# A fused attention and feed-forward block: the last key projections move between the first scores, and the tiles of each batch are finished in another order

## The chip, the cores and the metric

One core of a Trainium2 chip runs the whole block in one launch. The metric is the device time in microseconds (us) of one execution; before the change it is 468.28 us, the median of three runs (467.86 to 469.2).

## The reference, cut to what matters

The input x is 2 batches of 512 tokens, each 512 wide. Every operation is in float32.

```python
x = x + _layernorm(attention(_layernorm(x)))      # 32 heads of 16, causal softmax
x = x + _layernorm(ffn(_layernorm(x)))            # layernorm without gain or bias
# ffn: hidden = silu(bit(x, gate_w)) * bit(x, up_w); out = bit(hidden, down_w)
# bit(x, w): thr = mean(|w|) * 0.7; wq = sign(w) * (|w| > thr); x @ (wq * scale).T
# gate_w, up_w: 2048 x 512; down_w: 512 x 2048
```

## The kernel before, in words

The kernel has two blocks with a barrier of all engines between them. Inside a block each engine runs its own list of instructions in order; semaphores tie the lists together. PE is TensorE, DVE VectorE, ACT ScalarE, POOL GpSimd, and SP issues every DMA, in order.

**Projections.** PE works through 24 units of twelve matmuls (L542, L545): "v" units, one for each of 8 tiles of 128 tokens, and "q" and "k" units, one for each 128 rows of the weight (c) and each batch (b). The order is v0 to v3, four q of batch 0, v4 to v7, four q of batch 1, four k of batch 0, four k of batch 1. Units rotate through four PSUM banks (`proj`), which are the first two of the three `pair_ps` pairs that the scores use later. After a q or k unit ACT writes a half-precision part (L699, `parts`), DVE the full value (L838, `full`), POOL the low part (L446), and SP stores both parts to DRAM (L367, L368). `parts` has four buffers, so ACT waits for the store of four units before. The k weights need a high copy by ACT (L654) and four low parts by POOL (L417, `w_low`) over the place of the q weights. Into the same stretch fall the sums of absolute values of the three ternary weights (`abs_sum`, twelve chunks on ACT, L666), their thresholds (L770 to L773), the integer scale factors (`unit_of`), and the ternary gate weights on DVE (L779 and L784).

**Attention.** SP loads queries and keys of a group of 4 heads of one batch from DRAM (`load_operands`, four DMAs a group, four slots, before in `w_sb`). There are 16 groups. Step n computes the scores of group n (six pieces, `scores`, L573 and L581) whose maxima DVE takes (L884), turns the maxima (L634), which come back to the operands by a small DMA (L392), computes the shifted scores of group n-2 (L595) for the exponential on ACT (L725), clears later keys on POOL (L474), and multiplies with the values of group n-3 (L617) into the bank `o_ps`. Scores wait for a free pair, so the second and third piece of step 0 wait for the last units' `full`.

**Second block, its start.** For each of the 8 token tiles, PE turns the attention output (L1012) and projects it (L1021); DVE adds the bias (L1221), takes the statistics, and, in stages of two tiles, one reciprocal root (L126 to L133) for the new pair of tiles and the pair before; ACT normalises (L1125); DVE adds x (L1229) and takes statistics again; ACT normalises (L1134) and makes the high part (L1139), POOL the low part (L1354, `x2_low`), PE turns both (L1034), and ACT or DVE copies them (L1119, L1211). POOL also makes the first ternary up and down weights (L1326 to L1329); the down weight stands in its list between `x2_low` 1 and 2.

**Feed-forward.** For each batch 16 steps k: PE gate and up (L1084, eight matmuls each), then down of step k-1 (L1061, eight matmuls, high and low part over four tiles). ACT silu (L1164), DVE product (L1295), ACT high part (L1170), DVE low part (L1298). In batch 0 DVE also makes two ternary weights a step (L1248, L1254), and at k = 1 it runs the whole last stage of statistics. POOL prepares these weights (L1342, L1348). At the end of a batch DVE scales four tiles (L1267), takes statistics (L1273), ACT normalises (L1180), DVE adds (L1284), SP stores (L1390).

## Time and profile before

| what | us |
|---|---|
| median of three runs | 468.28 |
| profiled execution, its own time | 468.19 |
| span of the profiled execution, first to last instruction | 466.5 |
| busy in the span: PE / DVE / ACT / POOL | 413.1 / 296.8 / 224.1 / 167.8 |
| mean granted TensorE clock | 0.955 of full |

A row of the timeline gives start, duration, engine, line, operation, output and inputs, shapes and the number of instructions merged; in square brackets stands how long the engine had been idle and whose signal ended it. A row of windows gives, for a stretch, its length, the busy time and count of each engine, the granted clock and the DMA share.

### The profile page before, as it was taken

How to read it: one execution, taken by the hardware profiler on the slowest of the kernel's cores; microseconds unless marked ns; L12 is line 12 of the kernel's file. 1: busy time of each engine (PE TensorE's matmuls, PEld its weight loads, DVE VectorE, ACT ScalarE, POOL GpSimd, SP SyncE). 2: the span in 40 equal slices, each digit the busy share in tenths (PEclk: the TensorE clock that was granted, in tenths of full speed). 3: DMA queues.
4: the chain of work that ended last, by engine and by line, in shares of the span. 5: the costliest groups of instructions: out<-in, count | busy, mean ns of one | idle time of the engine just before them, and what ended most of it. 6: DMA issues, size and time to landing. Idle time of an engine off the chain costs nothing.

```text
span 466.5 us, 7508 instructions
## 1 busy us (share of the span) xinstructions
PE 413.1 (89%) x2874; PEld 231.3 (50%) x2874; DVE 296.8 (64%) x536; ACT 224.1 (48%) x285; POOL 167.8 (36%) x181
## 2 busy tenths in 40 slices
PE   0899979878999999998699869899999999999980
PEld 0677858633444444443354435455555545555550
DVE  5785795297898989894128978765454582232246
...
GB/s 267 404 420 309 292 67 128 207 107 70 36 71 38 69 38 70 37 37 11 306 286 10 0 46 91 89 92 91 22 0 0 1 83 9 0 1 0 2 0 90
DMA packets 32724, 45.47 MB, mean 97 GB/s; under 512 B 4272, under 2 KB 24752, under 8 KB 30768
## 3 DMA queue, kind: packets, MB, share of 16 engines
...
q8 instruction: 23, 0.38, 0.4%
...
## 4 chain that ended last, share of the span: by engine, by line
PE 36%; DVE 10%; ACT 2%; issue 1%; POOL 1%; POOLq 0%; DVEq 0%
PE down_ps L1061 11%; PE gate_ps L1084 11%; PE up_ps L1084 10%; PE down_ps L1021 3%; DVE stats L1273 1%; DVE hid L1295 1%; DVE hidL L1298 1%; ACT hidH L1170 1%; DVE stats L1232 1%; DVE home L1229 1%; DVE rtmp L132 1%; PE gate_ps L1012 1%; DVE home L1284 1%; DVE rtmp L131 1%; DVE rstd L133 1%
## 5 line engine op out<-in xcount | busy, mean ns | idle before, releaser
L884 DVE TENSOR_REDUCE mx<-pair 128x4 f32<-128x512 f32 (+2 forms) x96 | 97.1, 1044 | 12.7 <-PE pair L581 12.1
L725 ACT ACTIVATE raw<-pair,scale_e 128x1024 f32<-128x1024 f32 x80 | 88.7, 1114 | 29.1 <-PE pair L595 28.9
L474 POOL TENSOR_SCALAR_AFFINE_SELECT raw<-raw 128x512 f32<-128x512 f32 x64 | 39.8, 634 | 86.0 <-ACT raw L725 86.0
L1084 PE MATMUL gate_ps<-x2T,gate_t 128*128 128x512 f16 x256 | 62.5, 388 | 1.9 <-ACT x2T L1119 1.9
L1295 DVE SCALAR_TENSOR_TENSOR hid<-up_ps,us_n,silu 128x512 f32<-128x512 f32 x32 | 24.0, 751 | 61.8 <-PE up_ps L1084 61.8
L1084 PE MATMUL up_ps<-x2T,up_t 128*128 128x512 f16 x256 | 60.7, 380 | 0.0
L1061 PE MATMUL down_ps<-w_sb,hidH 128*128 128x512 f32 x128 | 56.3, 440 | 2.9 <-DVE hidL L1298 2.9
L617 PE MATMUL o_ps<-raw,above 128*32 128x256 f32 (+2 forms) x640 | 47.9, 393 | 4.5 <-POOL raw L474 4.3
L1170 ACT ACTIVATE hidH<-hid 128x512 fp32r<-128x512 f32 x32 | 20.2, 632 | 65.1 <-DVE hid L1295 65.1
L1061 PE MATMUL down_ps<-w_sb,hidL 128*128 128x512 f32 x128 | 51.0, 398 | 0.0
L1164 ACT ACTIVATE silu<-gate_ps,gs_n 128x512 f32<-128x512 f32 x32 | 21.9, 685 | 57.4 <-PE gate_ps L1084 57.4
L545 PE MATMUL pair<-xT,w_sb 128*128 128x512 f32 x192 | 45.6, 393 | 1.1 <-POOL w_sb L417 1.1
L573 PE MATMUL pair<-w_sb 48*128 48x128 f16 (+3 forms) x256 | 37.3, 331 | 4.9 <-DVE full L838 3.0
L1084 PEld LDWEIGHTS up_ps<-x2T,up_t 128*128 128x128 f16 x256 | 25.2, 98 | 30.6 <-issue 0.8
L1084 PEld LDWEIGHTS gate_ps<-x2T,gate_t 128*128 128x128 f16 x256 | 23.0, 99 | 34.3 <-issue 9.6
L545 PEld LDWEIGHTS pair<-xT,w_sb 128*128 128x128 f32 x192 | 35.5, 188 | 8.7 <-POOL w_sb L417 1.5
L1298 DVE TENSOR_TENSOR hidL<-hid,hidH 128x512 fp32r<-128x512 f32 x32 | 22.4, 701 | 22.3 <-ACT hidH L1170 22.3
L595 PE MATMUL pair<-w_sb 50*128 50x512 f16 (+3 forms) x256 | 32.7, 313 | 1.8 <-DMA w_sb<-nm 1.4
L581 PE MATMUL pair<-later_keys,diag 64*128 64x128 f16 (+1 forms) x384 | 33.3, 254 | 0.0
L446 POOL TENSOR_TENSOR parts<-full,parts 128x512 f16<-128x512 f32 x16 | 23.6, 1485 | 23.9 <-DVE full L838 23.7
L1061 PEld LDWEIGHTS down_ps<-w_sb,hidH 128*128 128x128 f32 x128 | 24.1, 188 | 12.0 <-DVE hidL L1298 2.2
L1021 PE MATMUL down_ps<-home,v_sb 128*128 128x512 f32 x64 | 29.8, 609 | 0.0
(126 smaller groups left out, 561.3 us busy)
## 6 DMA issues: line engine op xcount, KB each, us to landing
...
```

The lines of the kernel that those rows point to most:

```text
L474: pool.affine_select(out=tri, in_=tri, compare_op=ALU.is_ge, fill=0.0, base=0, pattern=[[0, GH], [1, P]], channel_multiplier=-1).then_inc( ...
L545: mm = pe.matmul(proj[n % 4][:, :], w_sb[:, slot, wp, k, c * P:(c + 1) * P], xT[:, xp, k, b * L:(b + 1) * L], start=first, stop=last)
L573: pe.matmul(bank[:, a, i * w:(i + 1) * w], qs(s)[rows, j, r * P:w], ks(s)[rows, j, 0:w], start=i == 0, stop=False, skip_group_check=True)
L581: mm = pe.matmul(tri, diag[rows, e, :], later_keys[rows, e, 0:n, :], start=False, stop=e == 1, skip_group_check=True)
L595: mm = pe.matmul(bank[:, a, c:c + L - k * P], ks(s)[rows, j, k * P:(k + 1) * P], qs(s)[rows, j, k * P:L], start=True, stop=True, skip_grou ...
L617: mm = pe.matmul(o_ps[2 * HD * h:2 * HD * (h + 1), q0 * P:q1 * P], vals[:, g % 2, k, h, :], turned_probs(g, k, h)[:, (q0 - k) * P:(q1 - k) ...
L725: act.activation(probs[:, g % 2, u, :, :], bank_of("exp", g, u)[:, :, :], ACT.Exp, scale=scale_e[:, 0:1]).then_inc(a_exp, 1)
L884: dve.tensor_reduce(maxima[:, :, pairs[0]:pairs[-1] + 1, r], bank_of("max", n, u)[:, :, 0:len(pairs) * w].rearrange("p a (j t) -> p a j t" ...
L1021: mm = pe.matmul(y_ps[t % LT][:, :], attnT[:, t % 2, k, :], wo_sb[:, k, :], start=k == 0, stop=k == KT - 1)
L1061: mm = pe.matmul(y_ps[t][:, :], part[:, a, t * P:(t + 1) * P], down_t[:, ht, :], start=first and p == 0, stop=last and p == 1)
L1084: mm = pe.matmul(banks[a][:, :], w[:, kt, bass.ds(ht * P, P)], x2T[:, part, kt, b * L:(b + 1) * L], start=kt == 0 and part == 0, stop=kt = ...
L1295: dve.scalar_tensor_tensor(out=hid[:, a, :], in0=u_ps[a][:, :], scalar=us_n[:, bass.ds(ht, 1)], in1=silu[:, a, :], op0=ALU.mult, op1=ALU.m ...
```

## The change

Units: the q units of batch 0 are split around v4 to v7, then k of batch 0, q of batch 1, k of batch 1. The last four (k of batch 1, n = 20 to 23) leave the projection loop: they run inside attention steps 0 and 1, after score pieces 2 and 5, one after another in `o_ps`. The operand slots move from `w_sb` to `home[:, 2:4]`, where x is loaded again later. `proj_bank` gives the bank of a unit.

```diff
+            def operands_as(dtype):
+                return home[:, 2:4, :].bitcast(dtype).rearrange("p a c -> p (a c)").rearrange(
+                    "p (s o j t) -> p s o j t", s=SLOTS, o=2, j=PAIRS)
...
             units = []
             for b in range(B):
                 units += [("v", b * LT + t, b) for t in range(LT)]
-                units += [("q", c, b) for c in range(KT)]
-            units += [("k", c, b) for b in range(B) for c in range(KT)]
+                units += [("q", c, 0) for c in (2 * b, 2 * b + 1)]
+            for b in range(B):
+                units += [("q", c, b) for c in range(KT) if b]
+                units += [("k", c, b) for c in range(KT)]
...
+            EARLY = N - KT
+            UNIT_AT = {(0, 2): EARLY, (0, 5): EARLY + 1, (1, 2): EARLY + 2, (1, 5): EARLY + 3}
...
-            buffer_of = {"v": 0, "q": 1, "k": 2, 0: 3, 1: 4, 2: 5, 3: 6, 4: 7, 5: 8, 6: 9, 7: 0, 8: 1, 9: 7, 10: 8, 11: 9}
+            buffer_of = {"v": 0, "q": 1, "k": 2, 0: 3, 1: 4, 2: 5, 3: 6, 4: 7, 5: 8, 6: 9, 7: 0, 8: 1, 9: 9, 10: 0, 11: 2}
...
-                    pe.wait_ge(s_full, NQK - 2 * (-1 - i))
+                    pe.wait_ge(s_full, NQK - KT - 2 * (-1 - i))
...
+            def proj_bank(n):
+                return proj[n % 4] if n < EARLY else o_ps[:, :]
```

SP: stores and loads in a new order; x is loaded again only after the last shifted scores.

```diff
+                for n in range(EARLY):
+                    if n == FIRST_K + 1:
+                        sp.wait_ge(s_asum, 7)
+                        load_raw(9)
+                        sp.wait_ge(s_wL, 2 * KT)
+                        sp.wait_ge(s_sq, 3)
+                        load_raw(11)
+                        sp.wait_ge(a_kones, 2 * SLOTS)
+                    if n == FIRST_K + 3:
+                        sp.wait_ge(s_asum, 8)
+                        load_raw(10)
+                    if units[n][0] != "v":
+                        store(n)
+                    if n in (FIRST_K + 1, FIRST_K + 3):
+                        c = (n - FIRST_K) // 2
+                        wait_stored(units.index(("q", c, 0)))
+                        wait_stored(FIRST_K + c)
+                        load_operands(sp, 2 * c)
+                        load_operands(sp, 2 * c + 1)
+                store(EARLY)
+                store(EARLY + 1)
...
-                    if 2 <= n < NG:
+                    if n == SLOTS:
+                        wait_stored(FIRST_K + 2)
+                        wait_stored(FIRST_K + 3)
+                    if n == NG // B:
+                        for i in range(EARLY, N):
+                            wait_stored(i)
+                    if SLOTS <= n < NG:
...
+                    if n == 2:
+                        store(EARLY + 2)
+                        store(EARLY + 3)
...
+                sp.wait_ge(a_s2, FS * NG)
```

POOL: all key ones ahead, the four low parts of the k weights in one go.

```diff
+                def key_ones():
...
+                    pool.wait_ge(s_asum, 6)
+                    pool.wait_ge(s_low, 2)
+                    for s in range(SLOTS):
+                        for a in range(2):
+                            pool.memset(operand_pairs[HALF * a + HALF // 2:HALF * (a + 1), s, 1, :, :],
+                                        SHIFT_UNIT_PAIR).then_inc(a_kones, 1)
+                    pool.wait_ge(a_kones, 2 * SLOTS)
...
+                    if n == LAST_V:
+                        key_ones()
...
-                            if n == LAST_V + 1 + max(k - 1, 0):
+                            if n == LAST_V + 1:
...
-                    if n in (FIRST_K, FIRST_K + 1):
-                        pool.wait_ge(s_proj, FIRST_K)
-                        pool.wait_ge(s_low, unit_place[n] + 1)
```

PE: `project(n)` is the old body of the loop over units, with other waits.

```diff
+                def project(n):
...
-                        pe.wait_ge(s_wL, KT * ("qk".index(kind) + 1))
+                        if n != FIRST_K:
+                            pe.wait_ge(s_wL, KT * ("qk".index(kind) + 1))
+                        else:
+                            pe.wait_ge(s_wH, 2)
...
+                    if n >= EARLY:
+                        if n > EARLY:
+                            pe.wait_ge(s_full, unit_place[n - 1] + 1)
...
+                            if n == FIRST_K and wp == 1:
+                                pe.wait_ge(s_wL, KT + k + 1)
...
+                for n in range(EARLY):
...
+                    project(n)
...
-                    if n == 12:
+                    if n == 10:
                         square_sum(1)
-                    if n in (8, 14, 22):
-                        threshold_sum((8, 14, 22).index(n))
+                    if n in (8, 15):
+                        threshold_sum((8, 15).index(n))
...
+                        if g == 0:
+                            pe.wait_ge(s_full, NQK)
...
+                        if (n, u) in UNIT_AT:
+                            project(UNIT_AT[n, u])
+                        if n == 1 and u == 0:
+                            threshold_sum(2)
```

ACT (first two pieces; `high(n)` is the old L699 step) and DVE (`unit_done(n)` is the old L831 and L838 step):

```diff
-                    if n in (6, 7, 8, 9):
+                    if n in (6, 7, 8):
...
-                    if n == 10:
+                    if n == LAST_V:
                         square_sums(1)
-                        abs_sum(7)
-                    if n == LAST_V:
                         w_high(1)
-                    if n in (13, 15, 17, 19):
-                        abs_sum((13, 15, 17, 19).index(n) + 8)
-                act.wait_ge(s_asum, 3 * CH)
+                    if n in (11, 13, 14, 17):
+                        abs_sum((11, 13, 14, 17).index(n) + 6)
...
+                        if (n, u) in ((0, 1), (0, 4)):
+                            abs_sum(10 + u // 4)
+                        if n == 2 and u == 0:
+                            act.wait_ge(s_asum, 3 * CH)
+                        if (n, u) in UNIT_AT:
+                            high(UNIT_AT[n, u])
...
-                        for t in range(LT, TT):
-                            normed(t)
+                        normed(4)
+                        normed(5)
+                        unit_of(0)
                     if n == 3:
-                        unit_of(0)
+                        normed(6)
+                        normed(7)
...
+                    if n == 9:
+                        bound_part(1)
...
-                        bound_part(1)
-                    if n == 13:
                         unit_of(1)
-                    if n == 15:
+                    if n == 16:
                         threshold(1)
-                    if n == 23:
-                        threshold(2)
...
+                        if (n, u) in UNIT_AT:
+                            unit_done(UNIT_AT[n, u])
+                        if n == 1 and u == 0:
+                            threshold(2)
```

Second block: stages of other tiles (`NEW` new tiles, `OLD` tiles whose x is added). In batch 1 the down matmuls of the last three steps run at the end, tile by tile; the high and low parts of the last two have buffers of their own. `ds_n` is now made in place, and the raw rings have five buffers instead of six.

```diff
+            NEW = ((0, 1), (2, 3), (), (4, 5, 6, 7), ())
+            OLD = ((), (0, 1), (2, 3), (), (4, 5, 6, 7))
...
-            RD = 6
+            RD = 5
...
+            LATE = 3
+            lateH = sb("lateH", [P, LATE - 1, L], F32R, ph)
+            lateL = sb("lateL", [P, LATE - 1, L], F32R, ph)
...
+                def down_late(b):
+                    for t in range(LT):
+                        for i in range(LATE):
+                            ht = HT - LATE + i
+                            if t == 0:
+                                pe.wait_ge(f_hl, b * HT + ht + 1)
+                            for p, part in enumerate((hidH, hidL) if i == 0 else (lateH, lateL)):
+                                mm = pe.matmul(y_ps[t][:, :], part[:, 1 if i == 0 else i - 1, t * P:(t + 1) * P], down_t[:, ht, :],
+                                               start=False, stop=i == LATE - 1 and p == 1)
+                        mm.then_inc(f_y, 1)
...
+                    if b == B - 1 and k == HT - 1:
+                        down(b, b * HT + HT - LATE - 1, HT - LATE - 1, (HT - LATE - 1) % 2, False, False)
+                    elif b == B - 1 and k == HT:
+                        down_late(b)
+                    elif k != 0 and not (b == B - 1 and k >= HT - LATE):
                         down(b, n - 1, HT - 1 if ht is None else ht - 1, 1 - a, k == 1, k == HT)
```

Second block, ACT, DVE, POOL and SP (`add_bias`, `measure_y`, `add_x`, `measure_x`, `aggregates`, `roots` are the parts of the old `norms`):

```diff
+                norm_x(1, 0, 1)
                 copy_attnT(LT + 3)
-                norm_x(1)
+                norm_x(1, 1, 2)
+                norm_x(2, 0, 1)
                 copy_x2T(0)
-                norm_x(2)
-                norm_y(2)
+                norm_x(2, 1, 2)
...
+                        if late(b, ht) and ht > HT - LATE:
+                            act.activation(lateH[:, ht - HT + LATE - 1, :], hid[:, a, :], ACT.Copy).then_inc(f_hh, 1)
...
+                    if b == 0 and k == 4:
+                        norm_y(3)
+                    if b == 0 and k in (10, 11):
+                        norm_x(4, 2 * k - 20, 2 * k - 18)
...
+                norm(1, (0, 1))
+                for t in (2, 3):
+                    act.wait_ge(f_oS, t - 1)
+                    act.activation(xr[:, LT + t, :], xr[:, LT + t, :], ACT.Identity, bias=nmrF[:, LT + t:LT + t + 1]).then_inc(f_oA, 1)
...
+                for p in range(3):
+                    for t in NEW[p]:
+                        add_bias(t)
+                    measure_y(p)
+                    add_x(p)
+                    measure_x(p)
+                    aggregates(p)
+                    roots(p)
+                for t in NEW[3]:
+                    add_bias(t)
+                copy_x2T(1)
...
+                def scale_and_measure(b):
+                    for t in range(LT):
+                        dve.wait_ge(f_y, b * LT + t + 1)
+                        wait(dve, f_o, (b - 1) * LT + t + 1)
+                        dve.tensor_tensor(y1[:, t, :], y_ps[t][:, :], ds_n[:, :], ALU.mult).then_inc(f_ys, 1)
+                        if t >= 1:
+                            mark(dve.bn_aggr(mvF[:, b * LT + t - 1, :], statsF[:, b * LT + t - 1, :]))
+                        dve.wait_ge(f_ys, b * LT + t + 1)
+                        link(dve.bn_stats(statsF[:, b * LT + t, :], y1[:, t, :]))
+                    link(dve.bn_aggr(mvF[:, b * LT + LT - 1, :], statsF[:, b * LT + LT - 1, :]))
+                    ts = slice(b * LT, (b + 1) * LT)
+                    rstd_of(mvF[:, ts, 1], mvF[:, ts, 0], rstdF[:, ts], nmrF[:, ts], rtmp, f_r)
...
+                def finish(b):
+                    for t in (2, 3):
+                        i = b * LT + t
+                        dve.scalar_tensor_tensor(out=xr[:, i, :], in0=y1[:, t, :], scalar=rstdF[:, i:i + 1], in1=xr[:, i, :],
+                                                 op0=ALU.mult, op1=ALU.add).then_inc(f_oS, 1)
+                    dve.wait_ge(f_n, b * LT + 2)
+                    dve.tensor_tensor(xr[:, b * LT + 1, :], xr[:, b * LT + 1, :], y1[:, 1, :], ALU.add).then_inc(f_oV, 1)
...
                     if b == 0 and k == 1:
-                        norms(STAGES - 1)
+                        measure_y(3)
+                        aggregates(3)
+                    if b == 0 and k == 3:
+                        roots(3)
+                    if b == 0 and k == 5:
+                        add_x(4)
+                    if b == 0 and k == 7:
+                        measure_x(4)
+                        aggregates(4)
+                    if b == 0 and k == 9:
+                        roots(4)
...
-                    if h == 2:
+                    if h == HT - 2:
                         x2_low(4)
                         x2_low(5)
...
+                pool.wait_ge(f_n, LT + 1)
+                pool.tensor_tensor(xr[:, LT, :], xr[:, LT, :], y1[:, 0, :], ALU.add).then_inc(f_oP, 1)
...
-                for t in range(TT):
-                    sp.wait_ge(f_o, t + 1)
+                for t, ready, count in [(t, f_o, t + 1) for t in range(LT)] + [(6, f_oA, 1), (4, f_oP, 1), (7, f_oA, 2), (5, f_oV, 1)]:
+                    sp.wait_ge(ready, count)
```

## Rows read from the trace of the kernel before

**Rows 1.** Windows by stage: length, busy PE, PEld, DVE, ACT, POOL, clock, DMA share, GB/s.

```profile
90.40:104.57 14.17, 9.05 (x83) 3.96 (x83) 11.06 (x16) 1.04 (x2) 2.05 (x2) 0.60 0.45 145
104.57:112.76 8.19, 7.05 (x57) 2.99 (x59) 6.90 (x8) 5.47 (x6) 1.45 (x3) 0.50 0.19 52
112.76:121.98 9.22, 9.11 (x103) 3.69 (x100) 6.53 (x8) 6.03 (x8) 3.44 (x7) 0.77 0.15 44
199.00:206.63 7.63, 7.41 (x103) 3.31 (x101) 6.87 (x10) 6.09 (x7) 2.84 (x6) 1.00 0.13 38
273.67:366.29 92.62, 89.82 (x416) 50.01 (x417) 56.12 (x101) 30.82 (x45) 51.39 (x33) 0.98 0.17 49
```

**Rows 2.** Timeline of PE over the projections and the first scores.

```profile
36.22 0.63 PE L502 MATMUL pair<-identf,v_sb 128*128 128x128 f32 x4 [0.97 <-DVE xT L765]
...
63.80 0.36 PE L517 MATMUL misc<-asum,ones 128*128 128x4 f32 x2 [1.95 <-issue]
...
68.14 19.35 PE L545 MATMUL pair<-xT,w_sb 128*128 128x512 f32 x84 [1.12 <-POOL w_sb L417]
...
94.27 0.61 PE L573 MATMUL pair<-w_sb 48*128 48x512 f16 x2 [3.02 <-DVE full L838]
```

**Rows 3.** Timeline of POOL at the low parts of the k weights.

```profile
55.70 2.56 POOL L417 TENSOR_TENSOR w_sb<-raw,w_sb 128x512 fp32r<-128x512 f32 x2 [10.46 <-ACT w_sb L654]
...
64.75 3.34 POOL L417 TENSOR_TENSOR w_sb<-raw,w_sb 128x512 fp32r<-128x512 f32 x1
```

**Rows 4.** Timeline of DVE beside the second of these.

```profile
64.41 2.54 DVE L784 SCALAR_TENSOR_TENSOR gate_t<-home,nthr,above 128x2048 f16<-128x2048 f32 x1
```

**Rows 5.** The tile `parts`: its stores' time to landing.

```profile
DMA to landing us min/median/max: 2.1/2.2/3.9
```

**Rows 6.** Timeline of ACT and DVE at the last key unit.

```profile
92.59 0.78 ACT L699 ACTIVATE parts<-pair,bias,unit 128x512 f16<-128x512 f32 x1 [4.28 <-DMA k_parts<-parts]
...
93.40 0.81 DVE L838 TENSOR_SCALAR full<-pair,unit,bias 128x512 f32<-128x512 f32 x1 [4.25 <-ACT parts L699]
```

**Rows 7.** Costliest groups of the page: the maxima of the scores.

```profile
L884 DVE TENSOR_REDUCE mx<-pair 128x4 f32<-128x512 f32 (+2 forms) x96 | 97.1, 1044 | 12.7 <-PE pair L581 12.1
```

**Rows 8.** Timeline of PE at the start of the second block.

```profile
232.94 1.86 PE L1012 MATMUL gate_ps<-identf,home 128*128 128x128 f32 x8 [1.50 <-POOL ident L1318]
...
239.06 0.60 PE L1012 MATMUL gate_ps<-identf,home 128*128 128x128 f32 x4
...
270.16 0.67 PE L1034 MATMUL gate_ps<-ident,xh 128*128 128x128 f16 x8 [2.75 <-POOL xh L1354]
...
273.67 3.60 PE L1084 MATMUL gate_ps<-x2T,gate_t 128*128 128x512 f16 x8 [1.12 <-ACT x2T L1119]
```

**Rows 9.** Timeline of POOL there.

```profile
267.32 1.17 POOL L1329 TENSOR_TENSOR w_sb<-below,w_sb 128x512 fp32r<-128x512 bf16 x1
268.94 1.15 POOL L1354 TENSOR_TENSOR xh<-v_sb,xh 128x512 f16<-128x512 f32 x1 [0.46 <-ACT xh L1139]
```

**Rows 10.** Timeline of PE in the feed-forward of batch 0 and where batch 1 starts.

```profile
294.92 0.47 PE L1061 MATMUL down_ps<-w_sb,hidH 128*128 128x512 f32 x1 [1.67 <-DVE hidL L1298]
...
364.84 0.62 PE L1034 MATMUL up_ps<-ident,xh 128*128 128x128 f16 x8 [0.30 <-POOL xh L1354]
...
366.29 1.89 PE L1084 MATMUL gate_ps<-x2T,gate_t 128*128 128x512 f16 x8 [0.83 <-ACT x2T L1119]
```

**Rows 11.** Timeline of all engines at the end.

```profile
451.67 0.50 PE L1061 MATMUL down_ps<-w_sb,hidH 128*128 128x512 f32 x1 [0.35 <-DVE hidL L1298]
...
452.44 2.48 DVE L1267 TENSOR_TENSOR v_sb<-down_ps,ds_n 128x512 f32<-128x512 f32 x4 [0.83 <-PE down_ps L1061]
...
454.85 2.46 DVE L1273 BATCH_NORM_STATS2 stats<-v_sb 128x6 f32<-128x512 f32 x4
...
460.34 2.93 ACT L1180 ACTIVATE v_sb<-v_sb,nmr,rstd 128x512 f32<-128x512 f32 x4 [9.45 <-DVE nmr L1207]
...
461.91 2.44 SPq L1390 DMA_DIRECT2D out<-home  x4
```

181 lines of the change are left out of this document (89 added, 92 removed).

## The prediction

> **What bounds the kernel now.** I read the windows by stage first, then the timeline of PE with the reason of each wait, then the engine behind each reason. Outside the fills PE is the bound: a steady attention step holds 7.41 us of PE in 7.63 and the feed-forward of batch 0 89.8 in 92.6 [rows 1]. What a reordering can win is the time in which PE waits or runs slowly. There are five such places: the projections' waits of 0.97, 1.95 and 1.12 us and 3.02 at the third score piece [rows 2]; attention steps 0 to 3, up to 121.98, where the granted clock is 0.60, 0.50 and 0.77, that is mostly 1.2 GHz instead of 2.4 [rows 1]; the start of the second block; 1.67 us at the down of step 2 [rows 10]; and the end, from 451.67 [rows 11]. The span is 466.5 us and the profiled execution 468.19, so 1.7 lie outside; its time is 0.1 from the median of 468.28, and I subtract from 468.2.
>
> **Projections, up to the third score piece.** Seven units take 19.35 us, 2.76 each [rows 2]. Four units leave the path ahead of it: 11.06. `unit_of(0)` now stands before two of the normalisations, ACT gets its first high part about 1.5 earlier, and the 0.97 wait for x goes; I take all of it. The 1.95 wait was for `unit_of(1)`, which PE itself no longer needs so early: gone. The 1.12 wait for a low part is replaced. The first k unit now starts at n = 12, near 53.29 - 0.97 = 52.3 (before, unit 12 began where three v units end, at 53.3). `w_high(1)` waits for unit 9, about two units earlier, at 46.7, and takes 1.9, so POOL starts the four low parts at 48.6. Two take 2.56 undisturbed, one took 3.34 [rows 3] because DVE ran a ternary of 2.54 over it [rows 4]. Between 48.6 and 57 stand on DVE two `above` and one ternary. Bounds: four at 1.28 are done at 53.7, before PE asks for them (no wait); four at 3.34 end at 62, a wait of 6.5. I walk the list: two by 51.6, the third behind the ternary at 54.8, the fourth behind an `above` at 56.9, which PE would want at 55.0: a wait of 1.9. Then unit 19 ends at 52.3 + 1.9 + 8 x 2.76 = 76.3 and the first two pieces at 76.9.
>
> The third piece still waits for `full` of the last unit ahead of it. Before, that was late since ACT waited 4.28 for a store [rows 6]. SP now issues three chunk loads, eight operand loads and the store of unit 14, and again eight after unit 15. ACT's high part of unit 19 needs the store of unit 15. POOL's low parts queue behind DVE's ternaries, so I have that store issued near 74.7; a landing takes 2.1 to 3.9 [rows 5], more here, because a chunk of 1 MB is ahead: 78. Plus 0.78 and 0.81 [rows 6] and the hand-overs: 79.8. The piece moves from 94.27 to 79.8: **-14.5**.
>
> Here a rule can be weighed. The Trainium skill, "SBUF — State Buffer", section "SBUF: two separate sides", says that a DVE operation with two SBUF inputs and a GpSimd one exclude each other for the whole instruction. By that rule the trace agrees: 3.34 beside 1.28. Without such a lock the low parts would cost 1.28 each and the sum would be 1.9 lower.
>
> **The fill, steps 0 and 1.** From the third piece to the scores of step 2 it was 104.57 - 94.27 = 10.3. Now: piece 0.4, unit 20 2.76, high 0.8, `full` 0.85: `full` of 20 at 84.6. Unit 21 waits for it (one bank): +4.4, 89.0. Behind this `full` wait on DVE the first maximum of step 1 (0.7) and threshold 2 (0.55), and PE's turn of the maxima waits for both; with the turn and one piece 1.95, so unit 22 starts at 90.95, `full` at 95.4. Unit 23 runs 95.4 to 98.1, then the scores of step 2. DVE's twelve maxima, 1.01 each [rows 7], fall in the same time. That is 18.3 instead of 10.3: **+8.0**. Bounds: PE's own work at full speed is 11.06 + 12 x 0.38 = 15.6 (+5.3); at half speed the units alone add 11 (+19).
>
> **Steps 2 and 3.** They took 8.19 and 9.22 at clock 0.50 and 0.77 [rows 1]. If the units keep the clock up, step 2 is bound by its six maxima and the negated maxima, 6.4 plus hand-overs, 6.8; step 3 is a steady one of 7.63 plus 0.3: **-2.7**. If not, 0.
>
> **A dip of the clock.** PE has twice been granted half after a short wait: after 1.50 us idle the first turns took 1.86 for eight where four take 0.6 with the overhang, and after 2.75 and 1.12 the first gate took 3.60 instead of 1.89 [rows 8, 10]. Each cost about 2.0 in all. In the fill there is an idle stretch of about 2 us before the turn of the maxima. After 1.67 idle in a busy stretch nothing fell [rows 10]. I take one dip: **+2.0** (0 to 2.7).
>
> Together attention starts its fourth step 7.2 earlier.
>
> **The x load** goes from about 221 to after the last shifted scores at 225. It is needed by `add_x` near 253, so it costs nothing; if its cover went, 2 MB would take some 7 us.
>
> **Start of the second block.** DVE no longer ties tiles 2 and 3 to the new tiles 4 and 5: without two bias additions and two statistics (2.4) and a wait, the root is ready near 264 instead of 267.4. But POOL's list has the first down weight between low parts 1 and 2, and that ends at 268.5; before, low part 2 started at 268.94 with 0.46 idle [rows 9]. So 0.46 to 0.6 of the 3.5 come through: **-0.6**. The cold gate (3.60) stays.
>
> **Feed-forward, batch 0.** The last stage's statistics at k = 1 made PE wait 1.67 [rows 10]. Now DVE gets pieces of 2.9, 2.6, 2.5, 2.9 and 2.6 us at k = 1, 3, 5, 7, 9, beside 2.8 of its own in a step of 5.4 (92.62 for sixteen steps and the turns [rows 1]), with 3 us of slack between a product and the down that uses it: **-1.7**. ACT's 3.0 at k = 4 and two times 2.9 fit as well. At the turn to batch 1 the low parts of tiles 6 and 7 are there, the 0.30 wait and a bit of the copies go [rows 10]: **-0.5**.
>
> **The end.** PE's matmuls are the same number in another order; the wait of 0.35 goes [rows 11], since twelve matmuls now stand between the last up and the first use of its hidden part. Scaling and statistics of tiles 0 to 2 fall under PE's work. After the last matmul (453.5) it was 6.8 to the start of ACT at 460.34; now one scale, one statistics, one aggregate and thirteen small operations, 0.65 + 0.65 + 0.2 + 2.6 = 4.1: -2.7. Behind it SP issued its first store at 461.91, 1.6 after, and four at 0.61 each [rows 11]. Now the first tile in SP's order has passed three ACT operations of 0.73, 2.3 after. That is +0.7. End: **-2.3**. Bounds: -3.0 to -1.0.
>
> **Sum.** -14.5 + 8.0 - 2.7 + 2.0 - 0.6 - 1.7 - 0.5 - 2.3 = -12.3, so 468.2 - 12.3 = **455.9 us**.
>
> **Rivals.**
> No dip, and the store of unit 15 in time: without the 2.0 and some 1.0 of the wait, 452.9. For it: 1.67 of idle did not lower the clock. Against: the fill has several gaps behind each other.
>
> Queues: SP's operand loads and chunks delay the stores, or POOL's low parts fall behind DVE. The 4.28 wait [rows 6] is such a case, and the operand loads are now ahead of more units. It costs 2 to 4: 459.
>
> New stalls in the feed-forward: DVE's pieces stand behind two ternaries, and POOL's operations stretch them. If the five places cost 0.3 each, 457.5. The 1.67 of before came from 6.3 us in one step, so I hold it unlikely.
>
> Slower: PE enters the fill at 1.2 GHz, after the wait for the last `full`, and stays there. Then the four units cost 5.5 each, +11.1, and steps 2 and 3 give nothing back, +2.7; instead of the one dip that is 453.9 + 13.8 = 467.7. It is slower once a second further step runs at 9.2 instead of 7.6; with three, 472.5. For it: from 94 on PE kept half the clock for 23 us although it was 3.9 of 4 us busy at times, and after 3.02 idle. Against: ahead of the fill PE is busy throughout, and each unit is 2.76 us without a gap. The Trainium skill, "TensorE: Matmul & The Clock Gate", section "HAM oscillation — how this bites in real kernels", has the same mechanism: idle stretches between bursts let each burst start slow. By that rule this case would be the likeliest if every gap counted; the trace agrees only in part, with its 1.67 that cost nothing.
>
> **How the numbers follow.** Forecast 0.45 (its own range 454.5 to 457.3), no dip 0.22, queues 0.18, new stalls 0.07, slow clock with a time near before 0.03, slower 0.05. The range of 452.3 to 460 takes in the first four. A difference under 0.3% (1.4 us) cannot be told from none here. Faster 0.92, same 0.03, slower 0.05.
>
> **What would show it.** PE's third score piece near 80 and step 2 near 98 to 100; the granted clock in 77 to 100 mostly at 1.0, with one dip; low parts of k of over 2 us where a ternary runs; the first gate about 8 earlier than 273.67; no wait of PE at the down of step 2; ACT's last normalisation about 13 us earlier than 460.34. I am wrong if the clock is half through steps 0 to 3, if ACT waits for stores longer than 2 us, or if the second block starts more than 1 us better than by the shift.

## The result: 463.06 us, less than half of the gain that was forecast

The changed kernel takes 463.06 us (median of four, 461.34 to 465.72) against 468.41 for the kernel before (467.86 to 469.2) in the same comparison: ratio 0.9876, 95% interval 0.9836 to 0.9917. That is 5.4 us (1.2%) faster; 12.3 were forecast, and 463.06 lies outside the range of 452.3 to 460. Its profiled execution took 463.89 with a span of 462.2, where before had 466.5: 4.3 less. I set the readings below against that span.

Page of the profile after, busy tenths of TensorE (PE) and granted clock in 40 slices of 11.6 us:

```profile
PE   1999996788999999999789959999999999999990
PEclk9999999787999999999989979999999999999997
```

The clock is lower in the slices from 81 to 116 us, and again in 231 to 243 (the start of the second block) and 266 to 277 (its first gate). Windows by stage (columns as in [rows 1]): wait for the third score piece, fill (steps 0 and 1), steps 2 and 3, feed-forward of batch 0.

```profile
75.70:82.88 7.18, 0.87 (x16) 0.53 (x16) 1.68 (x3) 3.13 (x5) 2.07 (x2) 0.80 1.07 367
82.88:105.67 22.79, 19.81 (x117) 13.72 (x118) 14.47 (x19) 5.47 (x8) 4.63 (x4) 0.84 0.33 110
105.67:122.25 16.58, 14.72 (x159) 6.09 (x160) 12.31 (x15) 12.23 (x14) 6.94 (x11) 0.79 0.20 62
273.74:364.24 90.50, 89.67 (x417) 50.18 (x418) 59.72 (x110) 32.19 (x47) 50.31 (x32) 0.98 0.19 56
```

Before, step 4 of attention began at 121.98 (end of the third window of [rows 1]); now it begins at 122.25. The first block took four units out of the projections and got nothing for it. What was won lies in the feed-forward (90.50 instead of the last window of [rows 1], 92.62) and after it.

Timeline of PE in the first block, the rows that answer to [rows 2]:

```profile
75.73 0.29 PE L628 MATMUL pair<-home 48*128 48x128 f16 x4
...
82.88 0.61 PE L628 MATMUL pair<-home 48*128 48x512 f16 x2 [6.31 <-DVE full L910]
83.63 4.48 PE L591 MATMUL o_ps<-xT,w_sb 128*128 128x512 f32 x12
89.92 3.00 PE L591 MATMUL o_ps<-xT,w_sb 128*128 128x512 f32 x12 [0.70 <-DVE full L910]
95.68 0.28 PE L695 MATMUL misc<-identf,mx 128*16 128x128 f32 x1 [1.57 <-DVE nthr L843]
96.32 4.61 PE L591 MATMUL o_ps<-xT,w_sb 128*128 128x512 f32 x12
102.74 3.00 PE L591 MATMUL o_ps<-xT,w_sb 128*128 128x512 f32 x12 [0.70 <-DVE full L910]
```

PE reaches the scores at 75.73, then waits 6.31 us. The four `x12` rows are units 20 to 23. Units 20 and 22, each behind a longer wait, take 4.48 and 4.61 us; 21 and 23, each behind 0.70, take 3.00.

The 6.31 comes from ScalarE (ACT), whose high parts wait for the stores of earlier units to land (to set beside [rows 6]):

```profile
73.70 0.78 ACT L761 ACTIVATE parts<-pair,bias,unit 128x512 f16<-128x512 f32 x1 [5.25 <-DMA k_parts<-parts]
...
77.69 0.78 ACT L761 ACTIVATE parts<-pair,bias,unit 128x512 f16<-128x512 f32 x1 [1.32 <-DMA k_parts<-parts]
81.20 0.78 ACT L761 ACTIVATE parts<-pair,bias,unit 128x512 f16<-128x512 f32 x1 [2.73 <-DMA k_parts<-parts]
```

Queue of SP in that time: behind the store at 63.50 come two chunks of 1 MB, the next store, eight operand loads, and only at 71.01 another store.

```profile
63.50 0.47 SPq L374 DMA_DIRECT2D k_parts<-parts  x1
64.01 0.45 SPq L344 DMA_DIRECT2D home<-in_downT  x1
64.56 0.39 SPq L344 DMA_DIRECT2D raw<-in_downT  x1
...
70.40 0.56 SPq L112 DMA_DIRECT2D home<-k_parts  x1
71.01 0.44 SPq L373 DMA_DIRECT2D k_parts<-parts  x1
...
72.02 0.46 SPq L344 DMA_DIRECT2D raw<-in_downT  x1
```

A third chunk follows at 72.02, just ahead of the store of unit 15 (72.53). The DMA engines are busy throughout (share 1.07, 367 GB/s in the first window above).

Start of the second block and end, the rows that answer to [rows 8] and [rows 11]:

```profile
269.80 0.62 PE L1134 MATMUL gate_ps<-ident,xh 128*128 128x128 f16 x8 [2.75 <-POOL xh L1529]
271.59 1.04 PE L1134 MATMUL gate_ps<-ident,xh 128*128 128x128 f16 x8 [1.16 <-POOL xh L1529]
273.74 3.60 PE L1195 MATMUL gate_ps<-x2T,gate_t 128*128 128x512 f16 x8 [1.11 <-ACT x2T L1235]
...
364.24 1.89 PE L1195 MATMUL gate_ps<-x2T,gate_t 128*128 128x512 f16 x8 [0.83 <-ACT x2T L1235]
...
450.69 0.40 PE L1175 MATMUL down_ps<-w_sb,lateL 128*128 128x512 f32 x1
...
455.55 1.52 ACT L1302 ACTIVATE v_sb<-v_sb,nmr,rstd 128x512 f32<-128x512 f32 x2 [10.48 <-DVE nmr L1333]
...
457.70 1.79 SPq L1567 DMA_DIRECT2D out<-home  x4
```

The start is where it was, with the same 3.60 us gate. From the last turn of attention to the first gate it took 42.83 us, 42.88 before. DVE's root let ACT begin 0.84 us earlier, but ACT's own list now holds a copy between the normalisations of tiles 2 and 3. Timeline of ACT before, then after:

```profile
267.39 0.81 ACT L1134 ACTIVATE v_sb<-home,nmr,rstd 128x512 f32<-128x512 f32 x1 [2.87 <-DVE nmr L1239]
...
268.77 0.80 ACT L1134 ACTIVATE v_sb<-home,nmr,rstd 128x512 f32<-128x512 f32 x1
```

```profile
266.55 0.81 ACT L1252 ACTIVATE v_sb<-home,nmr,rstd 128x512 f32<-128x512 f32 x1 [3.50 <-DVE nmr L1370]
...
267.94 1.00 ACT L1235 ACTIVATE x2T<-up_ps 128x1024 f16<-128x1024 f16 x1
268.84 0.80 ACT L1252 ACTIVATE v_sb<-home,nmr,rstd 128x512 f32<-128x512 f32 x1
```

Tile 3 follows tile 2 after 2.29 us instead of 1.38, which is 0.91 more, and the first gate follows tile 3 after 4.90 us in both kernels.

In the rest of the second block PE no longer waits 1.67 us at a down in batch 0 [rows 10]. The first gate of batch 1 begins 2.05 earlier, ACT's last normalisation 4.8 earlier (460.34 in [rows 11]).

### The profile page after: what moved, and what is told of

It is laid out like the page before. It is cut to its first block and busy times, and to the rows that moved or that the text cites. A ratio compares the mean times of both kernels' runs of the same rounds, so it can differ in the third digit from the quotient of the medians.

```text
span 462.2 us, 7519 instructions
## 1 busy us (share of the span) xinstructions
PE 412.1 (89%) x2874; PEld 232.6 (50%) x2874; DVE 297.8 (64%) x535; ACT 223.9 (48%) x285; POOL 171.5 (37%) x182
## 5 line engine op out<-in xcount | busy, mean ns | idle before, releaser
L1161 PE MATMUL down_ps<-w_sb,hidH 128*128 128x512 f32 x116 | 51.2, 442 | 0.9 <-DVE hidL L1463 0.9
L1291 ACT ACTIVATE hidH<-hid 128x512 fp32r<-128x512 f32 x30 | 18.9, 631 | 65.8 <-DVE hid L1456 65.8
L1161 PE MATMUL down_ps<-w_sb,hidL 128*128 128x512 f32 x116 | 46.3, 399 | 0.0
L1548 POOL TENSOR_TENSOR home<-home,v_sb 128x512 f32<-128x512 f32 x1 | 1.5, 1524 | 113.3 <-ACT v_sb L1302 113.3
L496 POOL TENSOR_TENSOR parts<-full,parts 128x512 f16<-128x512 f32 x16 | 27.5, 1729 | 38.2 <-DVE full L910 38.2
L628 PE MATMUL pair<-home 48*128 48x128 f16 (+3 forms) x256 | 34.7, 310 | 6.4 <-DVE full L910 6.3
L591 PE MATMUL pair<-xT,w_sb 128*128 128x512 f32 x144 | 34.2, 393 | 0.1
L650 PE MATMUL pair<-home 50*128 50x512 f16 (+3 forms) x256 | 31.8, 305 | 2.4 <-DVE mx L959 1.6
L636 PE MATMUL pair<-later_keys,diag 64*128 64x128 f16 (+1 forms) x384 | 30.9, 239 | 0.0
L1523 POOL TENSOR_SCALAR d_above<-d_raw,thr 128x512 bf16<-128x512 f32 x15 | 24.2, 1616 | 15.8 <-DVE w_sb L1385 15.8
```

What stands on the lines that cost most here:

```text
L496: pool.tensor_tensor(parts[:, i % PB, 1, :], full[:, i % RB, :], parts[:, i % PB, 0, :], ALU.subtract).then_inc(s_low, 1)
L591: mm = pe.matmul(proj_bank(n), w_sb[:, slot, wp, k, c * P:(c + 1) * P], xT[:, xp, k, b * L:(b + 1) * L], start=first, stop=last)
L628: pe.matmul(bank[:, a, i * w:(i + 1) * w], qs(s)[rows, j, r * P:w], ks(s)[rows, j, 0:w], start=i == 0, stop=False, skip_group_check=True)
L636: mm = pe.matmul(tri, diag[rows, e, :], later_keys[rows, e, 0:n, :], start=False, stop=e == 1, skip_group_check=True)
L650: mm = pe.matmul(bank[:, a, c:c + L - k * P], ks(s)[rows, j, k * P:(k + 1) * P], qs(s)[rows, j, k * P:L], start=True, stop=True, skip_grou ...
L1161: mm = pe.matmul(y_ps[t][:, :], part[:, a, t * P:(t + 1) * P], down_t[:, ht, :], start=first and p == 0, stop=last and p == 1)
```

## The experiments

Each kernel was timed in five rounds against the kernel before on the same chip; the medians of before were 469.17, 469.13, 468.68 and 469.23 in the four comparisons. The comparisons ran on different chips, so kernels of two of them are best set side by side by their ratios. The theory: all of the gain is in the second block, and in the first the stores and the clock ate it.

### Which half

`first_block_only` has the new first block with the old second, `second_block_only` the reverse.

```diff
 # first_block_only: hunks of the first block alone
+            EARLY = N - KT
...
 # second_block_only: hunks of the second block alone
+            LATE = 3
```

> Only the first block (projections and attention) is the new one; the second block is that of before. Theory A (from the two profiles: attention's last turn of the sums ends at 231.4 before and 231.6 after): the first block gains nothing in all, so 468.3, within 1 us of before. Theory B (the new stages at the start of the second block hide a gain of the first, because it waits for x, loaded later): then this kernel, with the old stages, is slower than before by 1 us or more. If the forecast of -7.2 for this part were right and the profiled run a bad one, it would be near 461.

> Only the second block is the new one; the first is that of before, and x is loaded early. Theory A: the whole gain of 4 to 5 us lies here: 468.4 - 4.3 = 464.1, and the spread between executions is as small as that of before (1.3 us), since the spread of the changed kernel (4.4 us) comes from its first block. Theory B (the parts need each other): gain of 2 or less.

`first_block_only` took 469.27 us, ratio 1.0021 (0.9995 to 1.0047); `second_block_only` 464.57, ratio 0.9915 (0.9881 to 0.9948). The first block is worth nothing, and the second (4.6 us) what the whole change is worth within the intervals: theory A. The interval of the first, from twelve runs, leaves at most 0.25 us of gain.

### The wait at the third score piece

```diff
 # filled_wait
+            FILLERS = 22
...
+                        if (n, u) == (0, 2):
+                            for i in range(FILLERS):
+                                pe.matmul(o_ps[:, :], w_sb[:, 0, 0, i % KT, 0:P], xT[:, 0, i % KT, 0:L],
+                                          start=True, stop=True, skip_group_check=True)
 # unit_in_wait
-            UNIT_AT = {(0, 2): EARLY, (0, 5): EARLY + 1, (1, 2): EARLY + 2, (1, 5): EARLY + 3}
+            UNIT_AT = {(0, 1): EARLY, (0, 4): EARLY + 1, (1, 2): EARLY + 2, (1, 5): EARLY + 3}
```

> The changed kernel, with 22 matmuls more of 512 columns between the second and third score piece, whose result is overwritten by unit 20; they take 4.8 us at 2.4 GHz inside a wait of 6.3. Theory clock: the wait of 6.3 us lowered the clock, and unit 20 took 4.48 instead of 2.76; with the wait filled the granted clock stays 1.0 there, unit 20 takes 2.8, and step 2 starts 1.7 earlier; time 461.3 or lower. Theory chain: the start of step 2 is set by the chain unit, high part, full value, next unit, in which the unit's own time counts in full, so it is the same 1.7; but if DVE's maxima set it, nothing comes through and the time stays 463.1. If the fillers delay the third piece (over 6.3 us), 1 to 2 slower.

> The changed kernel with units 20 and 21 one piece earlier: after the second and the fifth piece instead of the third and the sixth, so unit 20 runs while PE would wait for the full value of unit 19. Theory wait: 2.8 to 4.5 us of PE's work leave the path and the clock stays up through the third piece; step 2 starts 3 to 4.5 us earlier and the time is about 459.5. Theory queue: ACT's high part of unit 19 waits for a store until 81.2 and all that follows hangs on that queue (high part of unit 20 behind it, and behind a sum of absolute values), so unit 21 starts only about 2 us earlier: 461.

`filled_wait` took 463.71 us (0.9894, 0.9861 to 0.9927), `unit_in_wait` 464.81 (0.9917, 0.9885 to 0.9949): neither can be told from the changed kernel. Timeline of PE with the wait filled:

```profile
76.60 5.28 PE L684 MATMUL o_ps<-xT,w_sb 128*128 128x512 f32 x22
82.75 0.39 PE L629 MATMUL pair<-home 48*128 48x512 f16 x2 [0.86 <-DVE full L915]
83.18 3.00 PE L592 MATMUL o_ps<-xT,w_sb 128*128 128x512 f32 x12
...
93.75 0.28 PE L700 MATMUL misc<-identf,mx 128*16 128x128 f32 x1 [1.57 <-DVE nthr L848]
94.39 3.01 PE L592 MATMUL o_ps<-xT,w_sb 128*128 128x512 f32 x12
```

Its windows of the fill and of steps 2 and 3:

```profile
82.75:102.15 19.40, 16.43 (x118) 11.41 (x119) 14.47 (x19) 5.47 (x8) 4.65 (x4) 1.00 0.38 128
102.15:120.44 18.29, 15.89 (x159) 6.32 (x158) 12.33 (x15) 12.23 (x14) 6.94 (x11) 0.72 0.18 56
```

All units take 3.0 us, and the fill 19.40 instead of 22.79, so the clock cost 3.4 us there; the other 19.40 is work and hand-overs. That is twice what theory clock expected, because unit 22 ran at full clock too, although the 1.57 wait ahead of it was left as it was. But steps 2 and 3 then ran at a mean clock of 0.72 and took 1.7 us more, and the rest was lost at the end of attention: the last turn stood at 230.94, as in the changed kernel (230.91). In this execution what was gained at one place was lost at two later ones, where the clock was lower. `unit_in_wait` put unit 20 at 76.93, but the third piece came at 83.24: the high part of unit 19 still waited for its store. Its unit 21 began 2.9 us earlier (87.05) but took 4.45 at the lower clock, and step 2 began at 105.38 instead of 105.67. PE's order was not the limit, and the time of neither theory (459.5, 461) came.

### The queue

```diff
 # early_chunks
-                    if n == FIRST_K + 1:
+                    if n == LAST_V + 1:
                         sp.wait_ge(s_asum, 7)
                         load_raw(9)
...
-                    if n == FIRST_K + 3:
+                    if n == FIRST_K + 1:
                         sp.wait_ge(s_asum, 8)
                         load_raw(10)
```

> The kernel after, with the loads of chunks 9 and 11 issued on SP's queue ahead of the store of the k unit before (one store earlier) and chunk 10 two units earlier, so that no chunk is loaded while the operand loads and the last two stores of the projections are under way. Nothing else changes. Theory Q (the high parts of units 17 to 19 wait 5.25, 1.32 and 2.73 us because the stores share SP's one queue and the DMA engines with 2 MB of chunks and the operands): the wait for the store falls under 2 us, the third score piece comes near 80.5 instead of 82.88, and step 2 starts near 103.5; the total may still be the same, because the fourth step's start was not moved by a shorter fill in the run with filled waits. Theory R (the stores are late because SP is itself held by the low parts until 58 us, not by the chunks): the third piece stays at 82.5 or later, and if the chunks now hold SP longer, 84. Time by Q 462.5, by R 463.5 to 465.

It took 461.32 us (458.57 to 465.44), ratio 0.9856 (0.9814 to 0.9897). Timeline of PE, then windows of the fill and of steps 2 and 3:

```profile
79.22 0.39 PE L628 MATMUL pair<-home 48*128 48x512 f16 x2 [1.56 <-DVE full L910]
79.65 3.00 PE L591 MATMUL o_ps<-xT,w_sb 128*128 128x512 f32 x12
```

```profile
79.22:100.18 20.96, 17.98 (x118) 12.56 (x119) 14.46 (x19) 5.48 (x8) 4.83 (x5) 0.92 0.40 129
100.18:116.79 16.61, 14.64 (x159) 6.08 (x159) 12.30 (x15) 12.24 (x14) 6.95 (x11) 0.79 0.20 62
```

The third piece came at 79.22 (forecast for the changed kernel: 79.8), 3.7 us earlier, and ACT's last two high parts waited 0.86 and 0.27 us for stores instead of 1.32 and 2.73. The store of unit 15 was issued at 74.09 and had landed by 77.54: 3.4 us instead of up to 8.1. Chunks 9 and 11 are three stores earlier by this edit, not one as its forecast says, and now stand ahead of q stores; a wait of 3.93 us of ACT for one of those is new, at 66.63, but it does not reach the third piece. Of the seven profiles with the new first block in which the chunks stay where the change put them, the third piece stands at 82.75 to 83.73; of the four with early chunks at 78.77, 79.22, 79.91 and 81.69. So the chunks' place on the queue decides it, by 1 to 5 us. Whether the stores were late for their place in the queue or for the bandwidth that the chunks took beside them was not separated. In this execution step 4 began 5.5 us earlier and the time was 458.57, but that was the lowest of six; the medians differ by 1.7, less than the intervals.

### The start of the second block

```diff
 # down_last (POOL)
-                early_down(0)
                 x2_low(2)
                 x2_low(3)
+                early_down(0)
 # gate_warm (PE)
                     turn_x2(t)
+                    if t == 1:
+                        pe.wait_ge(c_y1, LT + 1)
+                    for i in range((10, 4, 4)[t - 1]):
+                        pe.matmul(y_ps[0][:, :], gate_t[:, 0, 0:P], gate_t[:, 1, 0:D], start=True, stop=True,
+                                  skip_group_check=True)
```

> The kernel after, with GpSimd's first early down weight moved behind the low parts of tiles 2 and 3 at the start of the second block. Nothing else changes. Theory G (in the kernel after, the first gate at 273.74 waits through the low parts 2 and 3, which stand behind that down weight until 268.6): low part 2 starts as soon as ACT has normalised tile 2, near 267.5 (root at 266.52), and the first gate comes 0.8 to 1.2 us earlier, near 272.7; the time is about 462.3. Rival V (what sets the start is DVE's root at 266.52, itself late because its small operations of 0.16 us took 0.54 to 1.0 beside GpSimd): the gate comes less than 0.4 earlier. If the small operations get short without GpSimd's down weight beside them, the root comes near 264.5 to 265 and the gate 2 us earlier or more: then V's cause is shown too.

> The kernel after, with 10, 4 and 4 matmuls of 128x512 (f16, 0.22 us each at full clock, about twice that at half) whose result is not used, put into TensorE's waits between the turned tiles 1, 2 and 3 at the start of the second block, so that the engine is busy before the first gate. Theory C (the first gate takes 3.60 us instead of 1.89, and the turns ahead of it run at half clock, because TensorE idled 2.75 and 1.1 us before): the first gate takes 1.7 to 1.9 us and the up matmuls behind it are full speed, the second step comes about 2.0 us earlier, time about 461.2. Rival D (the fillers themselves delay the turns of tiles 2 and 3, or the granted clock stays low in spite of the work): the gate still takes over 3 us or starts up to 2 us later, time 463 to 465.

`down_last` took 463.79 us (0.9901, 0.9866 to 0.9937): no gain that can be told. Its first gate came at 273.06, 0.7 earlier, theory G's bound missed by a little, since low part 3 waits for ACT. From the last turn of attention (231.14) to this gate it took 41.92 us, 0.9 less than in the changed kernel. The whole of that comes from DVE's root: ACT could begin tile 2 at 265.88 instead of 266.55, and from there to the gate both kernels took 7.2 us. So V has the path right, and part of V's cause is shown: two of the three long operations got short, but the root came at 265.8, not at 264.5 to 265. Timeline of DVE in the changed kernel, then in `down_last`:

```profile
263.30 1.00 DVE L125 SCALAR_TENSOR_TENSOR rstd<-rtmp,rstd 128x2 f32<-128x2 f32 x1
264.34 0.63 DVE L123 TENSOR_TENSOR rtmp<-rstd,rtmp 128x2 f32<-128x2 f32 x1
...
265.98 0.54 DVE L1370 SCALAR_TENSOR_TENSOR nmr<-mv,rstd 128x2 f32<-128x2 f32 x1
```

```profile
263.47 1.00 DVE L125 SCALAR_TENSOR_TENSOR rstd<-rtmp,rstd 128x2 f32<-128x2 f32 x1
264.51 0.16 DVE L123 TENSOR_TENSOR rtmp<-rstd,rtmp 128x2 f32<-128x2 f32 x1
...
265.68 0.16 DVE L1370 SCALAR_TENSOR_TENSOR nmr<-mv,rstd 128x2 f32<-128x2 f32 x1
```

Where GpSimd (POOL) runs nothing beside them, these operations take 0.16 us. Not each one beside it is longer: in the changed kernel five of them, from 265.00 to 265.94, took 0.16 while GpSimd ran from 264.27 to 265.83 and on. The operation of 1.00 us, beside low part 1, is in both kernels.

`gate_warm` took 461.29 us (0.9856, 0.9827 to 0.9885). Timeline of PE:

```profile
275.77 1.03 PE L1152 MATMUL down_ps<-gate_t 128*128 128x512 f16 x4
277.05 1.90 PE L1200 MATMUL gate_ps<-x2T,gate_t 128*128 128x512 f16 x8 [0.25 <-ACT x2T L1240]
```

The gate takes 1.90 instead of 3.60, theory C. In this execution the gate began 3.3 us later than in the changed kernel's: step 4 0.75 later, and the clock lower at the end of attention (0.87 in 226 to 232 us; 1.00 in the changed kernel's 224 to 232). All of it lies ahead of the last turn (234.23 instead of 230.91); from there to the gate it is 42.82 against 42.83, so the fillers do not delay the gate, and rival D is out. Its own time was 465.16, the median of the six 461.29. The median's 1.8 agrees with C's 1.7 to 2.0 but is less than the intervals.

### Everything warm, then both

```diff
 # warm_all: gate_warm, 22 before the third score piece, and
+                        if n == 2 and u >= 1:
+                            pe.wait_ge(s_full, NQK)
+                            fill(o_ps[:, :], 2 if u == 1 else 1)
...
+                        if n == NG + 2 and u == 0:
+                            pe.wait_ge(a_exp, FS * (NG - 1) + 3)
+                            fill(bank_of("exp", NG - 1, 2)[:, 0, :], 4)
...
+                            if g == NG - 1:
+                                fill(bank_of("exp", NG - 1, 2)[:, 0, :], 3)
 # chunks_warm: early_chunks and warm_all, 6 instead of 22, and
+                        if (n, u) == (1, 1):
+                            pe.wait_ge(s_full, unit_place[EARLY + 1] + 1)
+                            fill(o_ps[:, :], 6)
 # chunks_warm_down_last: chunks_warm and down_last
 # chunks_gate_warm: early_chunks and gate_warm
```

> The kernel after, with matmuls whose result is not used in every longer wait of TensorE: 22 before the third score piece, 7 of them in attention step 2, 4 before the last group's products and 3 before its last turn, and 10, 4 and 4 at the start of the second block. Theory W (what the first block lost is the granted clock: with the engine kept busy there too, steps 2 and 3 run at 1.0 and the shorter fill comes through): step 2 starts near 102, step 4 near 118.5 instead of 122.25, the last turns 3 us earlier than 230.91, and with the first gate at 1.9 us the time is 457 to 459. Rival S (steps 2 and 3 are bound by DVE's six maxima and by hand-overs, and fillers only take their place): step 4 at 120 to 122, the time 461 to 463, of which the gate is all of the gain. If the clock falls even though TensorE is busy 9 tenths, the window of steps 2 and 3 has PEclk under 0.8 beside PE over 8 of 10, and neither wait nor filler decides.

> The run with early chunks and the run with all fillers together: chunk loads 9, 11 and 10 ahead on SP's queue; matmuls whose result is not used before the third score piece (6 instead of 22, since the wait there is 1.56 us now), before the first turn of the maxima (6, new: there PE waited 1.57 for the negated threshold, and unit 22 behind it ran at half clock), in step 2, before the last products and the last turn, and at the start of the second block. Theory W (queue and clock are two separate losses, and both are in the first block): third piece near 79.5, units 20 to 23 all in 3.0 us, step 2 near 98.8, step 4 near 114.5 to 115.5 instead of 122.25, first gate near 264.5 to 265.5; time 451 to 453.5. Rival S (the shorter fill lets the clock fall somewhere later, as it did in the run with the filled wait): some later stretch has a mean granted clock under 0.9 and the time is 455 to 458.

> The same, with GpSimd's first early down weight behind the low parts of tiles 2 and 3. In the run with that alone DVE's root was 0.8 us earlier and low part 2 came 1.2 earlier, but the first gate only 0.7, since low part 3 waits for ACT. With the engine kept busy there, theory G: 0.5 to 0.9 us less than the run beside it, if its fillers (10 before tile 2) do not now delay tile 2's turn; rival: nothing, since the fillers fill 2.33 us and the wait is now shorter than that, and since the first down weight comes 3.5 us later.

> Early chunks and the fillers at the start of the second block alone. Against the run with early chunks it shows the cold gate (about -2.0: time 459.3), against chunks_warm what the fillers in the first block are worth: by theory W 6 to 7 us of it (two of the four units at half clock 3.1, steps 2 and 3 3.5). By rival S the two are within 3 us.

| kernel | median us (lowest, highest) | ratio (95%) |
|---|---|---|
| warm_all | 458.10 (457.08, 459.87) | 0.9773 (0.9750, 0.9797) |
| chunks_gate_warm | 457.90 (456.02, 462.05) | 0.9779 (0.9730, 0.9829) |
| chunks_warm | 453.43 (452.23, 455.54) | 0.9677 (0.9638, 0.9715) |
| chunks_warm_down_last | 453.19 (452.21, 454.27) | 0.9668 (0.9633, 0.9704) |

Page of `chunks_warm`, the clock, and its windows of the fill and of steps 2 and 3:

```profile
PEclk9999999999999999999999999999999999999997
```

```profile
81.69:101.48 19.79, 17.85 (x124) 12.47 (x125) 14.56 (x19) 5.48 (x8) 4.75 (x5) 1.00 0.36 123
101.48:116.75 15.27, 14.02 (x166) 6.42 (x166) 12.34 (x15) 12.16 (x14) 6.97 (x11) 1.00 0.22 68
```

Theory W holds for `chunks_warm`. With every longer wait filled the clock stays at 1.00 (2.4 GHz), steps 2 and 3 take 15.27 us instead of 16.58, and the fill's units 3.0 each. `chunks_warm` was expected at 451 to 453.5 and took 453.43; its third piece came 2 us later than hoped. `chunks_warm` less `chunks_gate_warm` is 4.5 us, under W's 6 to 7: the fillers in the first block are worth two thirds of what I gave them. Steps 2 and 3 gave 1.3 of the 3.5 that I had put on them. Part of the 4.5 shows only behind the last turn: from there to the first gate `chunks_warm` took 41.11 us and `chunks_gate_warm` 42.49, since the fillers at the end of attention keep the first matmuls of the second block at full clock. `chunks_gate_warm` itself was expected at 459.3.

`warm_all` reached 458.10, as W had it, but not by W's way: step 4 began at 120.69, not 118.5, which is in rival S's range, and the last turn came 1.4 us earlier, not 3. Its fillers do not shorten the store's wait, and unit 22, behind the 1.57 wait that it leaves open, took 4.60. The larger part of its gain is from the last turn on: 41.11 instead of 42.83 us to the first gate, and 1.7 at the gate. `down_last` on top brought 0.2 us by the medians, nothing that can be told; by the profiles the stretch from the last turn to the first gate fell from 41.11 to 40.26, as it did by 0.9 without fillers. Either combined kernel beats the kernel before by 15 us and the changed kernel by 10.

### A warm engine in the old order

```diff
 # before_warm: the kernel before, 12 ahead of the third score piece, and
+                        if (n < 2 and (n, u) not in ((0, 0), (0, 1), (1, 0))) or (n == 2 and u >= 1):
+                            fill(o_ps[:, :], 2 if n < 2 or u == 1 else 1)
...
 # and the fillers of warm_all at the end of attention and of gate_warm
```

> The kernel before, with the same kind of matmuls whose result is not used: 12 before the third score piece, two behind each later piece of steps 0 and 1, seven in step 2, 4 and 3 at the end of attention, 10, 4 and 4 at the start of the second block. It asks what a warm TensorE alone is worth in the old order. Theory W+O (clock and order are both needed): steps 0 and 1 stay near 10.3 us since DVE's maxima bound them, steps 2 and 3 give 2 to 3, the first gate 2: time near 464, against 453 for early chunks, fillers and the new order; of the 11 between them the second block brings 5 and the first block's new order 6. Rival K (nearly all of the 15 us is the clock): steps 0 to 3 fall from 27.7 to under 24 us and the time is 459 or less. Rival N (fillers only take the place of work): 467 to 469.

It took 465.38 us, ratio 0.9912 (0.9879 to 0.9945), and is 12 us over `chunks_warm_down_last`. Windows of its steps 0 and 1, 2 and 3:

```profile
95.64:106.62 10.98, 10.85 (x86) 5.11 (x87) 10.88 (x16) 0.27 (x1) 2.06 (x2) 1.00 0.27 83
106.62:121.76 15.14, 14.29 (x165) 6.34 (x165) 12.77 (x16) 11.43 (x13) 4.89 (x9) 1.00 0.20 55
```

In steps 0 and 1 DVE is busy 10.88 of 10.98 us: the maxima are the bound. Before, the same steps took 10.30 us at a clock of 0.50, with DVE busy 10.20 of them, so the half clock cost nothing there. Step 4 begins at 121.76, 0.2 earlier than before; in this execution the last unit ahead of the scores began 1.07 later than before (88.54, 87.47), ahead of every filler. W+O holds: with the same warmth the new order begins step 4 at 114.99 to 116.75. By these single executions, with the 1.07 taken off or not, the reordering of the first block is worth 4 to 7 us, once its queue and its clock are mended. The medians of `before_warm` and `chunks_warm`, from two comparisons, are 12.0 apart, of which the second block has 4.6.

## Why the prediction failed, step by step

The profiled execution gained 4.3 us of span where 12.3 were forecast. The 8.0 that are missing are 3.1 in the projections (the landing of one store), 2.5 in the fill and 1.9 in steps 2 and 3 (the granted clock, for the most part), and 0.5 at the start of the second block. The terms behind it held.

| step | forecast | measured (profile) | from |
|---|---|---|---|
| projections, to the third piece | -14.5 | -11.4 | 94.27 to 82.88 |
| fill, with the dip of 2.0 | +10.0 | +12.5 | 10.30 to 22.79 |
| steps 2 and 3 | -2.7 | -0.8 | 17.41 to 16.58 |
| rest of attention | 0 | -0.15 | 108.81 to 108.66 |
| start of the second block | -0.6 | -0.05 | last turn to first gate |
| feed-forward of batch 0 and turn | -2.2 | -2.1 | 92.62 to 90.50 |
| batch 1 and end | -2.3 | -2.25 | first gate to end, 100.21 to 97.96 |
| sum | -12.3 | -4.3 | spans |

**Projections: the mechanism right, a term mis-sized.** PE was there at 75.73 (forecast 76.3). The low parts of the k weights were late and no wait of 1.9 came: they took 7.31 us for four (1.83 each, against 1.28 and 3.34 in [rows 3]), done at 55.9, while PE waited only 1.00 for a small operation of DVE. The step that failed is the store of unit 15, which the prediction has issued near 74.7 and landed at 78. It was issued at 72.53, even earlier than the 74.7 of the prediction, and ACT's wait for it ended at 81.20: the landing took up to 8.1 us, not 3.3. I had listed three chunks and the operand loads, and charged one chunk. `early_chunks` moved the piece to 79.22, with a landing of 3.4, and so showed it. The rival "queues" named this and priced it at 2 to 4; it was 3.1. The prediction's own sign of being wrong, that ACT waits for stores longer than 2 us, came with 5.25 and 2.73.

**Fill: one dip assumed, the first missed.** At full clock the fill is 19.4 (`filled_wait`) against 18.3 forecast: 1.1 of work too little, since a unit takes 3.0 behind a hand-over and not 2.76. The clock cost 3.4, for I had the dip once, before unit 22 (4.61, as forecast), and not before unit 20, although my own numbers had PE idle from 76.9 to 79.8 there. Its "ahead of the fill PE is busy throughout" contradicts its own projection term. It was the rival "slower" in part: it had PE enter at 1.2 GHz, and it did, for one unit; units 21 and 23 came at full clock, so it did not stay there. The rule of the Trainium skill, "TensorE: Matmul & The Clock Gate", section "HAM oscillation — how this bites in real kernels", has idle stretches between bursts let each burst start slow. It was the better guide than my 1.67 that cost nothing: by that rule the trace agrees in the two units of four that stand behind a longer wait. It does not hold for each such wait: in `filled_wait` unit 22 took 3.01 behind the same 1.57.

**Steps 2 and 3: the wrong premise.** I wrote that warm units keep the clock up there. The clock fell at about 110.7 in the changed kernel, and in `filled_wait`, after units that had all run at 2.4 GHz, at about 107. The 15.9 of 18.3 us that PE was busy there are mostly the slow stretch itself, in which the same matmuls take longer. Windows from the start of step 2 to the fall in `filled_wait`, and of the same length in `chunks_warm`, where it did not fall:

```profile
102.15:107.10 4.95, 3.14 (x40) 1.45 (x39) 4.03 (x6) 3.97 (x5) 2.69 (x3) 1.00 0.29 96
```

```profile
101.48:106.40 4.92, 4.19 (x42) 2.06 (x43) 3.94 (x6) 3.75 (x5) 2.70 (x3) 1.00 0.34 114
```

Ahead of the fall PE was idle 1.8 of 4.95 us (1.8 of 5.0 in the changed kernel), with the fillers 0.7 of 4.92. 15.27 at full clock (`chunks_warm`) shows what was to be had: -2.1, not -2.7.

**Start of the second block: the wrong path.** The root was ready at 266.52, not 264; 1.8 of the 2.5 are four small operations of DVE that took 0.32 to 1.0 us instead of 0.16. I had 0.6 of the earlier root come through GpSimd's list, where the down weight stands ahead of low part 2. That list was not on the path: low part 3 came last, and it waited 0.63 us for ACT. What took the gain is ACT's copy between the normalisations of tiles 2 and 3, 0.91 us against the 0.84 of the earlier root, so -0.05 came instead of -0.6. That is read from the two timelines; no run has the copy at another place. `down_last` got its 0.9 through a shorter root, not through an earlier low part 2.

**Feed-forward and end: right** to 0.1 us each. The 1.67 of [rows 10] went, DVE's pieces caused no wait in batch 0, and the end came at -2.25, with the 0.92 us wait at a down of batch 1 the same in both kernels. The close match of the end is partly luck: from the start of the last matmul to ACT's normalisation it was 4.86 us instead of 6.93, -2.07 where -2.7 was forecast, and the stretch ahead of it gave -0.67 where -0.35 was.

**What stays open.** The six times of `early_chunks` spread over 6.9 us, with mean clocks from 0.959 to 0.970; the thirteen of before beside them over 3.0, and the six of `chunks_warm` over 3.3. Two pairs of traces show that the place of the dips differs between executions. `early_chunks` and `chunks_gate_warm` have the same first block: unit 20 took 3.00 us in one and 4.59 in the other, behind waits of 1.56 and 1.59, and the fill 20.96 and 22.52. The changed kernel and `gate_warm` have the same first block too, and from step 4 to the last turn they took 108.66 and 111.23. That this makes up the spread of the times is argued, not shown, since only one execution of each kernel has a trace. What exactly makes the clock fall was not settled; the fillers show only that more work ahead of it holds it.
